# Tokens sorted by expert into blocks of 128, and only the chosen expert computed

**Trace summary.** The page is one execution under the profiler, slowest core; times in us unless marked ns, Lnnn a source line. Parts: engine busy times, 40 slices in busy tenths (PEclk is TensorE's granted clock), DMA queues, the critical chain, the costliest instruction groups (busy, mean ns, idle before and its releaser), DMA issues.

```text
span 178.6 us, 3637 instructions
## 1 busy us (share of the span) xinstructions
PE 167.4 (94%) x1255; PEld 155.0 (87%) x1255; DVE 125.6 (70%) x402; ACT 76.3 (43%) x189; POOL 91.1 (51%) x147
## 2 busy tenths in 40 slices
PE   7755979999999899999999999999999999999992
PEld 4413545799999899999999999999999999999992
DVE  0499998859999982899999529999985533222211
ACT  2198574256643334645333445443323333333330
POOL 1069976927987863335533633353354333533331
PEclk9999999999999999999999999999999999999999
DMA  4999950000000000001000000010000001000001
GB/s 85 280 381 415 409 200 0 4 2 0 0 6 0 2 0 4 0 0 62 0 0 4 2 0 0 0 59 0 0 0 0 0 4 59 0 4 0 0 0 59
DMA packets 5052, 9.10 MB, mean 51 GB/s; under 512 B 624, under 2 KB 2800, under 8 KB 5040
## 3 DMA queue, kind: packets, MB, share of 16 engines
q1 hardware_dynamic: 4528, 8.52, 13.4%
q10 hardware_dynamic: 512, 0.43, 0.7%
HBM read 7.90 MB, written 1.05 MB: 50 GB/s over the span
## 4 chain that ended last, share of the span: by engine, by line
PE 69%; DVE 24%; DMA 3%; POOL 1%; issue 1%; ACT 1%; ACTq 0%; POOLq 0%; DVEq 0%
PE gu_ps L258 43%; PE y_ps L278 22%; DVE left L501 8%; DVE top L492 7%; DMA gamma_in<-gamma_raw_dram 3%; DVE kept L534 2%; DVE h L584 2%; PE gu_ps L220 2%; DVE gate_prod L574 1%; PE xt_ps L236 1%; DVE stream L541 1%; PE mix_ps L228 1%; DVE xn L560 1%; POOL rstd L723 1%; DVE left L509 1%
## 5 line engine op out<-in xcount | busy, mean ns | idle before, releaser
L698 POOL TENSOR_TENSOR h_lo<-h,h_hi 128x256 fp32r<-128x256 f32 x64 | 48.0, 751 | 70.8 <-ACT h_hi L391 70.8
L387 ACT ACTIVATE silu<-gu_ps 128x256 f32<-128x256 f32 x64 | 24.5, 383 | 71.5 <-PE gu_ps L258 71.5
L258 PE MATMUL gu_ps<-xt_hi,gu_hi 128*128 128x256 f32 (+1 forms) x256 | 52.5, 287 | 0.0
L258 PE MATMUL gu_ps<-xt_hi,gu_lo 128*128 128x256 f32 (+1 forms) x256 | 51.9, 284 | 0.0
L258 PE MATMUL gu_ps<-xt_lo,gu_hi 128*128 128x256 f32 (+1 forms) x256 | 51.8, 284 | 0.0
L584 DVE TENSOR_TENSOR h<-gu_ps,silu 128x256 f32<-128x256 f32 x64 | 26.5, 416 | 34.5 <-ACT silu L387 27.0
L258 PEld LDWEIGHTS gu_ps<-xt_hi,gu_hi 128*128 128x128 f32 x256 | 40.1, 193 | 0.7 <-issue 0.7
L258 PEld LDWEIGHTS gu_ps<-xt_hi,gu_lo 128*128 128x128 f32 x256 | 40.2, 193 | 0.0
L258 PEld LDWEIGHTS gu_ps<-xt_lo,gu_hi 128*128 128x128 f32 x256 | 40.0, 192 | 0.0
L391 ACT CAST h_hi<-h 128x256 fp32r<-128x256 f32 x64 | 25.7, 401 | 11.4 <-DVE h L584 11.2
L492 DVE MAX8 top<-left 128x8 f32<-128x256 f32 x78 | 28.9, 411 | 0.3
(11 more groups left out here) (69 smaller groups left out, 146.0 us busy)
## 6 DMA issues: line engine op xcount, KB each, us to landing
stage_gu<-w_gate_up_dram SPq DMA_DIRECT2D x8, 512.0 KB, 9.4
stage_d<-w_down_dram SPq DMA_DIRECT2D x8, 256.0 KB, 9.7
out_dram<-stream SPq DMA_DIRECT2D x7, 128.0 KB, 1.7
stream<-x_dram SPq DMA_DIRECT2D x1, 768.0 KB, 8.8
stream<-x_dram SPq DMA_DIRECT2D x1, 256.0 KB, 3.1
gate_sb<-gate_w_dram ACTq DMA_DIRECT2D x1, 256.0 KB, 5.8
ctx_sb<-ctx_t_dram SPq DMA_DIRECT2D x1, 192.0 KB, 6.5
out_dram<-stream ACTq DMA_DIRECT2D x1, 128.0 KB, 1.9
```

The costliest lines, as they stand in the source:

```text
L258: mm = pe.matmul(gu_ps[c % RING][:, j, :], w[:, c, j, k, :], xt[:, b, k * N:(k + 1) * N], start=(n == 0), stop=(n == 3 * KD - 1))
L387: nc.scalar.activation(silu[:, c % 2, :], gu_ps[c % RING][:, 0, :], ACT.Silu).then_inc(silu_ready, 1)
L698: nc.gpsimd.tensor_tensor(h_lo[:, c % RING, :], h[:, c % RING, :], h_hi[:, c % RING, :].bitcast(F32), ALU.subtract).then_inc(h_lo_ready, 1)
```

**Starting point.**

- median of 3 runs: 178.04 us (177.99 to 179.29)
- span of the profiled execution: 178.6 us
- TensorE busy: 167.4 us (94%)
- VectorE busy: 125.6 us (70%)
- GpSimd busy: 91.1 us (51%)
- ScalarE busy: 76.3 us (43%)
- DMA: 9.10 MB, mean 51 GB/s
- the chain that ended last: TensorE 69%, VectorE 24%, DMA 3%, GpSimd 1%

**Computes.**

```python
def _L0_xattn_ref(h, adj_raw, Wq, Wk, gamma_raw):
    # Q, K: four heads of h @ Wq.T, h @ Wk.T
    sim = jnp.einsum('bhnd,bhmd->bnm', Q, K) / (jnp.sqrt(jnp.float32(d)) * H)
    k = max(1, int(n * 0.3))                       # 76 of 256
    threshold = jax.lax.top_k(sim, k)[0][:, :, -1:]
    A_learned = jax.nn.sigmoid(sim) * (sim >= threshold)
    A_learned = (A_learned + jnp.swapaxes(A_learned, -1, -2)) * 0.5
    gamma = jax.nn.sigmoid(gamma_raw)
    return (1.0 - gamma) * adj_raw + gamma * A_learned

def _L0_ffn_ref(hidden_states, gate_w, w_gate, w_up, w_down):   # E=2, D=256, FF=1024
    x = hidden_states.reshape(-1, d)
    probs = jax.nn.softmax(x @ gate_w.T, axis=-1)
    sel = jnp.argmax(probs, axis=-1)
    top_w = jnp.take_along_axis(probs, sel[:, None], axis=-1)
    onehot = jax.nn.one_hot(sel, 2)
    h = jax.nn.silu(jnp.einsum('td,efd->etf', x, w_gate)) * jnp.einsum('td,efd->etf', x, w_up)
    y = jnp.einsum('etf,edf->etd', h, w_down)
    return jnp.einsum('etd,te->td', y, onehot * top_w)

x = x + _L0_xattn_ref(ctx_512, _layernorm(x), Wq, Wk, gamma_raw)
x = x + _L0_ffn_ref(_layernorm(x), gate_w, w_gate, w_up, w_down)
```

**Patch.** The kernel decides per token which expert it uses, as soon as a batch's second layer norm statistics exist. TensorE counts, with small matmuls, how many tokens of each expert came before; GpSimd writes each token's row (centred x, x, its scale and margin, its number) to a place in a DRAM buffer by an indirect DMA, the first expert's from the front, the second's from the back. SyncE reads blocks of 128 rows back. Nine blocks ("units") replace four batches of 256 tokens times two experts; a unit computes one expert, whose offset into the weights is a register's value. The units come in four segments of 1, 2, 2 and 4; segment b starts when batch b is sorted. In a unit, x and the hidden values are transposed on TensorE, gate and up are matmuls with 512 weight columns moving, and results go to `out` by an indirect DMA. In the first three segments ScalarE copies the PSUM results to SBUF, since GpSimd makes `h`, the low halves and the last sum there; in the fourth VectorE does these from PSUM. The first unit waits for all eight pieces of the weights. The diff, cut to its core:

```diff
...
+    UNITS = TOK // P + 1
+    SORTED = UNITS * P
+    SEGMENTS = [[0], [1, 2], [3, 4], [5, 6, 7, 8]]
...
+            def segment(self, b):
+                eng = self.eng
+                eng.wait_ge(count_ready, b + 1)
+                n1 = eng.value_load(count1[0:1, b:b + 1], min_val=0, max_val=N * (b + 1))
+                picks = []
+                if b < B - 1:
+                    full = held(eng, (N * (b + 1) - n1) // P, 0, R * (b + 1))
...
+                n1, picks = schedule.segment(b)
+                if b == B - 1:
+                    sp.wait_ge(pad_ready, 2)
+                    hole = sp.snap(TOK - n1, min_val=0, max_val=TOK)
+                    sp.dma_start(sorted_rows[bass.ds(hole, P), :], pad[:, :]).then_inc(pad_in, 16)
+                    sp.wait_ge(pad_in, 16)
+                sp.wait_ge(sorted_in[b], 16 * R)
+                for u, (blk, _) in zip(SEGMENTS[b], picks):
+                    if u >= NUX:
+                        sp.wait_ge(out_stored[u - NUX], 16)
+                    sp.dma_start(ux[:, u % NUX, :], sorted_rows[bass.ds(blk * P, P), :]).then_inc(u_in[u], 16)
+            for u in range(UNITS):
+                sp.wait_ge(out_stored[u], 16)
...
+            def transpose_x(u):
+                pe.wait_ge(u_in[u], 16)
+                if u:
+                    pe.wait_ge(xt_lo_ready if late(u - 1) else xt_copied, u)
+                for k in range(KD):
...
+            def up(n, e):
+                u, g = divmod(n, G)
+                if n >= 2:
+                    pe.wait_ge(h_ready, n - 1)
                 for j in range(2):
...
+                    for i, (a, w) in enumerate(((xt_hi, gu_hi), (xt_hi, gu_lo), (xt_lo, gu_hi))):
+                        if g == 0 and j == 0 and i == 0:
+                            pe.wait_ge(xt_hi_ready, u + 1)
+                        if g == 0 and j == 0 and i == 2:
+                            pe.wait_ge(xt_lo_ready, u + 1)
                         for k in range(KD):
...
+                            at = ((g * 2 + j) * KD + k) * 512
+                            mm = pe.matmul(gu_ps[2 * (n % 2) + j][:, :], a[:, u % 2, P * k:P * (k + 1)],
+                                           w[:, bass.ds(e * GU_E + at, 512)], start=(i == 0 and k == 0),
+                                           stop=(i == 2 and k == KD - 1))
+                    mm.then_inc(up_done if j else gate_done, 1)
...
+            def transpose_h(n):
+                pe.wait_ge(h_ready, n + 1)
+                if n:
+                    pe.wait_ge(ht_lo_ready if late((n - 1) // G) else ht_copied, n)
+                for c in range(4):
+                    mm = pe.matmul(ht_ps[:, P * c:P * (c + 1)], h[:, n % 2, P * c:P * (c + 1)], ident[:, :],
+                                   start=(c == 0), stop=(c == 3), is_transpose=True, skip_group_check=True)
...
+            def down(n, e):
+                u, g = divmod(n, G)
+                if g == 0 and u:
+                    pe.wait_ge(y_free, u)
+                for c in range(4):
+                    for i, (a, w) in enumerate(((ht_hi, d_hi), (ht_hi, d_lo), (ht_lo, d_hi))):
+                        if c == 0 and i == 0:
+                            pe.wait_ge(ht_hi_ready, n + 1)
+                        if c == 0 and i == 2:
+                            pe.wait_ge(ht_lo_ready, n + 1)
+                        mm = pe.matmul(y_ps[:, :], a[:, n % 2, P * c:P * (c + 1)],
...
+            def segment(b):
+                units = SEGMENTS[b]
+                _, picks = schedule.segment(b)
+                expert = dict(zip(units, (e for _, e in picks)))
+                first, end = G * units[0], G * (units[-1] + 1)
+                transpose_x(units[0])
+                for n in range(first, end + 2):
+                    if n < end:
+                        up(n, expert[n // G])
+                    ahead = n // G + 1 if n % G == G - 1 and n // G + 1 in units else None
+                    if ahead is not None:
+                        transpose_x(ahead)
+                    if first <= n - 1 < end:
+                        transpose_h(n - 1)
+                    if first <= n - 2:
+                        down(n - 2, expert[(n - 2) // G])
+                    if b < B - 1:
+                        if n == (first if b == 0 else first + 2):
+                            transpose_kept(b + 1)
+                        if n == (first + 2 if b == 0 else first + 3):
+                            count_before(b + 1)
...
+            count_before(0)
+            pe.wait_ge(w_lo_ready, PIECES)
+            pe.wait_ge(sim_copied, R * B)
+            for b in range(B):
+                segment(b)
...
+            def x_hi(u):
+                act.wait_ge(xt_ready, u + 1)
+                if late(u):
+                    nc.scalar.copy(xt_hi[:, u % 2, :], xt_ps[:, :]).then_inc(xt_hi_ready, 1)
+                else:
+                    if u:
+                        act.wait_ge(xt_lo_ready, u)
+                    nc.scalar.copy(xt_f[:, :], xt_ps[:, :]).then_inc(xt_copied, 1)
+                    act.wait_ge(xt_copied, u + 1)
+                    nc.scalar.copy(xt_hi[:, u % 2, :], xt_f[:, :]).then_inc(xt_hi_ready, 1)
...
+            def u_of(n):
+                u = n // G
+                act.wait_ge(up_done, n + 1)
+                if n % G == 0:
+                    act.wait_ge(w2r_ready, u + 1)
+                nc.scalar.activation(u_sb[:, n % 2, :], gu_ps[2 * (n % 2) + 1][:, :], ACT.Identity,
+                                     scale=w2r[:, u:u + 1]).then_inc(u_ready, 1)
...
+            def h_hi(n):
+                act.wait_ge(ht_ready, n + 1)
+                if n >= 2:
+                    act.wait_ge(down_done, n - 1)
+                if late(n // G):
+                    nc.scalar.copy(ht_hi[:, n % 2, :], ht_ps[:, :]).then_inc(ht_hi_ready, 1)
+                else:
+                    if n:
+                        act.wait_ge(ht_lo_ready, n)
+                    nc.scalar.copy(ht_f[:, :], ht_ps[:, :]).then_inc(ht_copied, 1)
+                    act.wait_ge(ht_copied, n + 1)
+                    nc.scalar.copy(ht_hi[:, n % 2, :], ht_f[:, :]).then_inc(ht_hi_ready, 1)
...
+            def copy_y(u):
+                act.wait_ge(down_done, G * (u + 1))
+                if u:
+                    act.wait_ge(o_ready, u)
+                nc.scalar.mul(y_sb[:, :], y_ps[:, :], 0.5).then_inc(y_copied, 1)
+                act.wait_ge(y_copied, u + 1)
...
+            def h_of(n):
+                u = n // G
+                dve.wait_ge(silu_ready, n + 1)
+                dve.wait_ge(up_done, n + 1)
...
+            def add_y(u):
+                dve.wait_ge(down_done, G * (u + 1))
+                dve.wait_ge(out_stored[u - 2], 16)
+                nc.vector.scalar_tensor_tensor(out=o[:, u % 2, :], in0=y_ps[:, :], scalar=0.5,
+                                               in1=ux[:, u % NUX, X1:X1 + D], op0=ALU.mult, op1=ALU.add).then_inc(o_ready, 1)
+                dve.wait_ge(o_ready, u + 1)
+                dve.sem_inc(y_free, 1)
...
+            def sort_rows(t):
+                pool.wait_ge(rstd2_ready, t + 1)
+                pool.wait_ge(row_ready, t + 1)
+                pool.wait_ge(dest_ready, t + 1)
+                for i in range(R * t, R * (t + 1)):
+                    nc.gpsimd.indirect_dma_start(
+                        out=sorted_rows[:, :], out_offset=bass.IndirectOffsetOnAxis(ap=dest[:, i:i + 1], axis=0),
+                        in_=rows[:, i, :], in_offset=None).then_inc(sorted_in[t], 16)
...
+            def x_lo(u):
+                pool.wait_ge(xt_hi_ready, u + 1)
+                nc.gpsimd.tensor_tensor(xt_lo[:, u % 2, :], xt_f[:, :], xt_hi[:, u % 2, :].bitcast(F32),
+                                        ALU.subtract).then_inc(xt_lo_ready, 1)
...
+            def h_of(n):
+                pool.wait_ge(silu_ready, n + 1)
+                pool.wait_ge(u_ready, n + 1)
+                if n >= 2:
+                    pool.wait_ge(ht_ready, n - 1)
+                nc.gpsimd.tensor_tensor(h[:, n % 2, :], u_sb[:, n % 2, :], silu[:, n % 2, :], ALU.mult).then_inc(h_ready, 1)
...
+            def add_y(u):
+                pool.wait_ge(y_copied, u + 1)
+                if u >= 2:
+                    pool.wait_ge(out_stored[u - 2], 16)
+                nc.gpsimd.tensor_tensor(o[:, u % 2, :], y_sb[:, :], ux[:, u % NUX, X1:X1 + D], ALU.add).then_inc(o_ready, 1)
+            def store(u):
+                pool.wait_ge(o_ready, u + 1)
+                nc.gpsimd.indirect_dma_start(
+                    out=out[:, :], out_offset=bass.IndirectOffsetOnAxis(ap=ux[:, u % NUX, ID:ID + 1].bitcast(U32), axis=0),
+                    in_=o[:, u % 2, :], in_offset=None, bounds_check=TOK - 1, oob_is_err=False).then_inc(out_stored[u], 16)
             nc.gpsimd.memset(minus_half[:, :], -0.5)
...
+            for at, (i, part) in enumerate(pieces):
+                if at == 0:
+                    continue
+                if at == 9:
```

(173 more changed lines are left out.)

632 lines of the change are left out of this document (301 added, 331 removed).

**Predicted.** The prediction took TensorE to bound the kernel from about 34 us on, with added serial time outweighing the saved matmuls. Its terms, 51 + 86 + 14 + 27 + 3 = 181 us, plus about 6 for slow clock restarts, gave 187 us, range 175 to 199.

**After the run.** New time over old: 1.173, so slower.

The changed kernel takes 210.21 us (median of 4 runs, 208.49 to 211.09), the kernel before 178.66 us beside it: a ratio of 1.173, 95% interval 1.163 to 1.183. It is 31.6 us slower.

The account below looks back on a forecast made before the run.

Parts of the forecast that it names:

- three turns: Between segments: next batch's sort queues behind the last store (copy, sum, indirect DMAs, landing, reload); 9 us, three times: 27.
- tail: At the kernel's end: the final store adds 3 us.
- start of the first unit: Before expert work: first unit waits for 24 weight parts on GpSimd, starting near 51 us instead of 34.
- nine units at the fast spacing: TensorE's expert work: nine units of 9.5 us take 86 us, where four batches took 140.
- fill, drain and waits inside the segments: Every segment fills and drains: 5 us for the one-unit segment, 3.5 for those of two, 2 for the last: 14.
- slow clock: TensorE idles in the gaps between work; slow restarts of its clock may add about 6 us.
- The unit's cost: One unit on TensorE: 24 matmuls of 512 columns (5.7 us), 24 of 256 (2.8), ten transposes (1.1): 9.5 us.
- The strongest way to the other side: Fast indirect DMAs: gap 6 us, start 48, 512-column matmuls slightly better than twice 256; ends near 168 us; faster 0.20.

**Why the prediction had the direction right and the size wrong.**

The change takes about two fifths of the expert work away from TensorE (86 us against 141.5) and adds waits; the prediction said that the waits win, at 187 us with a range of 175 to 199. Measured were 210.2 us against 178.7, 31.6 us slower. Had all nine units run at the fast spacing (that of a full clock, without waits), the change would have won 56 us. Against them stand, in the trace, three turns between segments (31.6 us), waits inside the segments (about 22), a later start (18.2), slow matmuls behind idle stretches (12.6) and a longer tail (1.4).

The main cause is serial time, and its largest piece the turns: each batch's sort stands at the end of a chain of sum, store, two indirect DMAs, landing and reload, in which TensorE stands still for 10.5, 10.4 and 10.7 us. When no unit waited for its own sort (each read the first block again, so that most tokens were not computed) the kernel took 189.0 us, 21.2 less. When GpSimd merely issued the sort ahead of the last sum and store, with all work kept, the turns fell by 14.1 us in all and the kernel by 13.7, to 196.6. The late start is serial time too: the first unit waits for all weights, at 52.1 us where the first expert matmul stood at 33.9; with three of eight pieces' low halves left out it started at 43.7, held by the first sort and reload, and the kernel took 201.6. No wait for the own sort and these low halves left out gave together 182.1 us, 1 to 2.5% above the kernel before.

Term by term, against the changed kernel's trace:

| term | predicted | measured |
|---|---|---|
| start of the first unit | 51 | 52.1 |
| nine units at the fast spacing | 86 | 86 |
| fill, drain and waits inside the segments | 14 | about 22 |
| three turns | 27 | 31.6 |
| tail | 3 | 4.6 |
| slow clock | 6 | about 12.6 |
| sum | 187 | 209 |

TensorE's pieces of the changed kernel's chain that the sizes below are read from (start, length; the first two open the third and the fourth segment, the others are at the fast spacing):

```profile
122.23 8.13 PE gu_ps L316 x24
...
163.25 8.08 PE gu_ps L316 x24
...
186.64 2.79 PE gu_ps L316 x12
...
190.09 1.42 PE y_ps L340 x12
```

- **The unit's cost was right.** 12 matmuls of 512 columns take 2.79 us and 12 of 256 take 1.42, so a unit is about 9.5 us with its ten transposes.
- **The start was right**: 24 parts of 1.22 to 1.3 us on GpSimd, with the scales and the first sort among them, end at 50.4 us.
- **The step that failed is the size of three serial terms, all too small**: the waits inside the segments (14 us predicted, about 22 measured), the slow clock (6 and 12.6) and the turns (27 and 31.6). The mechanisms are those of the prediction, but for the order of GpSimd's queue inside the segments, which it left out; together the three fall short by some 19 us, and the time with them out of the range.
- **The waits inside the segments**: 5 us of fill and drain were predicted for the first segment and 2 for the last, and both are near (about 4 and 2). For the two segments of two units 3.5 us each were predicted. They take 29.1 and 30.8 us, of which 19 are units, 0.4 the next batch's transposes, and 1.9 and 3.8 slow clock: some 7.7 us are waits. The prediction had taken each step's latency and not the order of GpSimd's queue, where the last low half stands behind another unit's sum and store and a scale (TensorE waits 2.9 us for it), nor that the second unit's transposes are issued only when its matmuls are already due (another 1.0 us). With VectorE doing the third segment's arithmetic it took 24.5 us instead of 30.8 and the kernel about 202 us.
- **The clock**: the prediction gave 6 us for slow restarts, from no row. Every segment opens behind a hole at the low clock, and its first 24 matmuls take 7.5 to 8.2 us instead of 5.6; the end of the first and of the third segment, behind waits for GpSimd, run slow besides. Against the fast spacing that is 12.6 us. Filling the holes with idle matmuls brought 8 to 10 us back, which also shows that idling is its cause.
- **The turns**: 9 us were predicted and 10.5 measured. The two DMA legs account for it. A sort DMA lands 2.7 to 3.1 us after its issue and a reload in 2.8, where 2 and 2 were assumed, by the 1.7 us of a plain 128 KB store; copy and sum took 2.0 us instead of 1.5, and the three issues 2.7 up to the last one's start instead of 3.3. The Trainium skill, "DMA: Bandwidth & Descriptors", section "Anatomy of one DMA — SWDGE (gpsimd) path", fits a DMA that GpSimd issues as about 2.0 us fixed plus the bytes at 436 GB/s. An estimate from it, for 128 rows of 2,064 bytes, is 2.6 us; the trace, at 2.7 to 3.1 for the sort, is a little above.
- **The strongest way to the other side**, a turn of 6 us and a start at 48, didn't come. With the sort issued early the turns were 6.4, 4.8 and 6.4 us, and the kernel was still 10% slower than before, so short turns alone would not have been enough.

Not tried: the first two segments on VectorE, where it has the ranking to do.

**What to carry to other kernels.**

Work that is skipped by a data-dependent choice pays only if the choice is known before the engine needs it. Here the expert work got 20.6 us shorter, and a scatter and a reload behind each segment's last store took 31.6 back, a later start another 18.2: count the legs of such a round trip (issue, landing, reload, each about 1 to 3 us) times the number of rounds, and ask whether the sort can be issued earlier; moved ahead of one sum and one store it gave back 13.7 us here. In a queue that runs in order, a wait is as long as what stands before it: list the queue's order at each segment's end, not the latency of the steps. And for every hole above a few microseconds add the slow matmuls behind it, here 1.9 to 2.6 us each time.

**What the runs showed of the hardware that was not expected.**

In the changed kernel a VectorE instruction with two SBUF inputs of 256 columns, 0.48 us at the median of eight, took 4.26 us once, and a pair of them 4.66, while GpSimd ran its subtractions back to back:

```profile
46.46 4.66 DVE L604 SCALAR_TENSOR_TENSOR kept<-sim,top,sig 128x256 f32<-128x256 f32 x2
46.75 2.47 POOL L753 TENSOR_TENSOR gu_lo<-stage_gu,gu_hi 128x512 fp32r<-128x512 f32 x2
49.19 1.25 POOL L757 TENSOR_TENSOR d_lo<-stage_d,d_hi 128x512 fp32r<-128x512 f32 x1
```

The pair ends 0.7 us after the last of GpSimd's three subtractions. The Trainium skill, "SBUF — State Buffer", section "Who interferes with whom", says that a VectorE instruction with two SBUF inputs contends with a GpSimd instruction that reads SBUF, over a port pair that the two engines share. The trace agrees in kind, and here VectorE seems to have waited through several of GpSimd's instructions in a row. With three pieces' subtractions left out, GpSimd had nothing to do beside the same pair (at 46.0 us), and the pair took 0.88 us; with only the sort moved, the subtractions stayed, and one of the pair took 4.24 us again. No run changed the overlap alone. It cost nothing in this kernel as far as the trace shows, since TensorE used the result only at 59 us.
